# Attention scores: one product a bank, from rows spread by DMA, with minus the maximum among its contraction rows

**Profile.** How to read it: one execution, slowest core, us unless ns; L and a number is a source line. 1 busy time by engine, 2 the same in 40 slices (tenths; PEclk the granted TensorE clock), 3 DMA queues, 4 the chain that set the end, 5 groups by cost and what they waited for, 6 DMA issues and landing times. The chain is left out here.

```text
span 691.3 us, 12564 instructions
## 1 busy us (share of the span) xinstructions
PE 473.0 (68%) x3966; PEld 360.7 (52%) x3967; DVE 459.5 (66%) x885; ACT 252.2 (36%) x475; POOL 283.0 (41%) x329
## 2 busy tenths in 40 slices
PE   0014442458999999999998377995199999999000
PEld 0013342345676676766765265764178888887000
DVE  7999957847586595865952478766057777776133
ACT  0212224122553635536355165676034444443000
POOL 0199984355353543535422203877001111111475
PEclk9997767658999999999999787999579999999555
DMA  6200002030303213032030220587522222221254
GB/s 156 68 1 1 0 0 73 0 97 2 100 2 99 55 47 99 0 99 67 32 99 1 65 62 1 180 246 244 185 74 77 77 78 78 78 76 39 83 159 137
DMA packets 38506, 52.45 MB, mean 76 GB/s; under 512 B 5616, under 2 KB 31856, under 8 KB 37968
## 3 DMA queue, kind: packets, MB, share of 16 engines
q1 hardware_dynamic: 33392, 36.52, 19.2%
q0 software_dynamic: 5088, 15.60, 6.9%
HBM read 27.07 MB, written 16.65 MB: 63 GB/s over the span
## 5 line engine op out<-in xcount | busy, mean ns | idle before, releaser
L758 DVE TENSOR_REDUCE at_cm<-at_ps 128x2 f32<-128x512 f32 (+1 forms) x96 | 60.4, 683 | 50.4 <-PE at_ps L937 49.7
L410 PE MATMUL s_ps<-s_a_re,s_zc 128*32 128x64 f32 x512 | 24.4, 290 | 78.7 <-DVE s_a_re L305 56.2
L1660 POOL DMA_DIRECT2D y_scratch<-ex_y x39 | 21.1, 540 | 134.2 <-DVE ex_y L1778 134.2
L648 POOL TENSOR_SCALAR_AFFINE_SELECT at_pt<-at_pt 128x512 f32<-128x512 f32 x64 | 43.0, 682 | 59.4 <-ACT at_pt L686 57.3
L686 ACT ACTIVATE at_pt<-at_ps 128x512 f32<-128x512 f32 x96 | 55.9, 600 | 20.3 <-PE at_ps L963 17.8
L1700 PE MATMUL ex_ps<-w_all,ex_h_hi 128*128 x156 | 59.3, 414 | 0.4 <-issue 0.4
L631 POOL TENSOR_TENSOR at_m<-at_qk,at_rope 128x256 f32<-128x256 f32 x32 | 33.7, 1075 | 62.2 <-DVE at_qk L766 62.2
L410 PEld LDWEIGHTS s_ps<-s_a_re,s_zc 128*32 128x32 f32 x512 | 17.4, 156 | 79.8 <-issue 79.8
L1683 PE MATMUL ex_ps<-w_all,ex_x_hi 128*128 x156 | 50.8, 407 | 1.2 <-DVE ex_x_lo L1753 0.8
L1736 ACT CAST ex_h_hi<-ex_ps 128x512 fp32r<-128x512 f32 x39 | 22.8, 585 | 74.7 <-PE ex_ps L1690 74.7
L1763 DVE TENSOR_TENSOR ex_hb<-ex_ps,shared_place 128x512 f32<-128x512 f32 x39 | 27.0, 692 | 29.9 <-PE ex_ps L1690 16.0
(11 more groups left out here) (258 smaller groups left out, 1433.1 us busy)
## 6 DMA issues: line engine op xcount, KB each, us to landing
ro_wst<-in_rw SPq DMA_DIRECT2D x16, 512.0 KB, 4.1
slots_scratch<-at_zero SPq DMA_DIRECT2D x8, 640.0 KB, 3.6
ex_xin<-slots_scratch SPq DMA_DIRECT2D x39, 128.0 KB, 2.2
y_scratch<-ex_y POOLq DMA_DIRECT2D x39, 128.0 KB, 2.2
at_km<-at_ka SPq DMA_DIRECT2D x32, 128.0 KB, 2.5
at_qm<-at_qc SPq DMA_DIRECT2D x32, 128.0 KB, 2.6
shared_place<-in_b_all POOLq DMA_DIRECT2D x1, 2048.0 KB, 7.5
out<-h_all SPq DMA_DIRECT2D x16, 128.0 KB, 1.8
```

Of the source, the lines that this page charges most:

```text
L410: last = pe.matmul(ps[half][32 * j:32 * j + 32, 64 * q:64 * q + 64], zc[half][:, 4 * q + j, :], a[half][:, 4 * q + j].rearrange("p b l -> ...
L648: g.affine_select(out=d, in_=d, compare_op=ALU.is_ge, fill=0.0, base=0, pattern=[[0, 4], [1, P]], channel_multiplier=-1).then_inc(msk_g, 1)
L758: v.tensor_reduce(dst, ps[:, SCORE + u % 4].rearrange("p (h k) -> p h k", h=4 if c == 0 else 2), AX_X, ALU.max).then_inc(mx_v, 1)
```

**Starting point.**

| quantity | value |
|---|---|
| time, median of 3 runs (lowest, highest) | 694.98 us (693.63, 695.33) |
| the profiled execution: its time, its span | 692.94 us, 691.3 us |
| granted TensorE clock over the span | 0.877 |
| stretch 251.9 to 280.4 us, one attention step of 28.5 us: busy PE, DVE, ACT, POOL | 27.72, 20.32, 13.65, 12.28 us |
| the same stretch: granted clock, DMA share, GB/s | 1.00, 0.23, 60 |
| attention, 150 to 384 us: busy PE, DVE, ACT, POOL | 218.90, 152.64, 106.00, 94.38 us |

**Task.**

```python
qkv = layernorm(h) @ W_attn.T + b_attn          # 8 sequences of 256 tokens, C = 256
q, k, v = split(qkv, 3, axis=2)                 # to 16 heads of 16
q, k = rope(q, k)
scores = einsum('bhqd,bhkd->bhqk', q, k) / sqrt(16)
w = softmax(where(causal, scores, -inf), axis=-1)
h = h + einsum('bhqk,bhkd->bhqd', w, v) @ W_o.T + b_o
```

**Change tried.** The scores of a pair of heads now come from one product. In `kp`, 64 rows a head hold high k, high k, low k (16 rows each) and ones; in `qp`, the matching rows hold low q, high q, high q, then the high and low part of minus the maximum, then zeros. `kp` (two heads on 128 partitions) and `qp` (zeros in the rows of the other head) are filled by 8 DMAs each a step; the two maximum rows of each head by 4 DMAs in the same step in which they are used, between the copy of `cz` and the scores. `km` is filled by 8 DMAs of 16 partitions instead of 4 of 32. k is staged and transposed once, not twice; `cz` is f32 now. TensorE's order changes: the transposes of the maximum come ahead of the output projection, `heads(0)` ahead of `scores(0)`; on ScalarE `copy_k(0)` comes ahead of `exponentials(0)`.

```diff
--- before.py
+++ after.py
...
-        st_ka = sb("at_st_ka", [P, NT, NH, 2, HS])
-        st_kb = sb("at_st_kb", [P, NT, NH, 2, HS])
+        st_k = sb("at_st_k", [P, NT, NH, 2, HS])
         qc = sb("at_qc", [P, NG, SEQ], F32R)
-        ka = [sb(f"at_ka{i}", [P, NG, SEQ], F32R) for i in range(2)]
-        kb = [sb(f"at_kb{i}", [P, NG, SEQ], F32R) for i in range(2)]
-        qm = [sb(f"at_qm{i}", [P, NG, 4, SEQ], F32R) for i in range(2)]
+        kc = sb("at_kc", [P, NG, SEQ], F32R)
+        kp = [sb(f"at_kp{i}", [P, PAIRS, SEQ], F32R) for i in range(2)]
+        qp = [sb(f"at_qp{i}", [P, PAIRS, 2, SEQ], F32R) for i in range(2)]
         km = sb("at_km", [P, NG, 4, SEQ], F32R)
         cm = sb("at_cm", [P, NT, NH])
-        cb = sb("at_cb", [P, NT, 2, NH], BF16)
-        cz = sb("at_cz", [P, SEQ], BF16)
+        cb = sb("at_cb", [P, NT, 2, NH])
+        cz = sb("at_cz", [2 * NH, SEQ], F32R)
...
-            eng.tensor_tensor(st_q[:, t, :, 1, :].bitcast(F32R), m1[:, t, 0:NH, :], st_q[:, t, :, 0, :],
+            eng.tensor_tensor(st_q[:, t, :, 0, :].bitcast(F32R), m1[:, t, 0:NH, :], st_q[:, t, :, 1, :],
                               ALU.subtract).then_inc(st_lo[t], 1)
-            eng.tensor_tensor(st_kb[:, t, :, 0, :].bitcast(F32R), m1[:, t, NH:, :], st_ka[:, t, :, 0, :],
+            eng.tensor_tensor(st_k[:, t, :, 1, :].bitcast(F32R), m1[:, t, NH:, :], st_k[:, t, :, 0, :],
...
+                if back:
+                    sp.wait_ge(cz_a, b + 1)
+                    for e in range(2):
+                        for c in range(2):
+                            sp.dma_start(qp[par][bass.ds(64 * e + MAX_ROW + c, 1), :, e, :].bitcast(F32),
+                                         cz[NH * c + e:NH * c + NH:2].bitcast(F32)).then_inc(max_in, 16)
                 if not front:
                     return
                 f, new = b + 1, 1 - par
-                for copied, count, out, src, landed in ((hd_k, 4, km, ka[new], km_in), (hd_q, 2, qm[new], qc, qm_in)):
-                    sp.wait_ge(copied, count * f + count)
-                    if isinstance(b, int) and copied is hd_q:
-                        sp.wait_ge(masks, f + 2)
-                    for j in range(4):
-                        rows = slice(32 * j, 32 * j + 32)
-                        sp.dma_start(out[rows, :, j, :].bitcast(F32), src[rows].bitcast(F32)).then_inc(landed, 16)
+                if isinstance(b, int):
+                    sp.wait_ge(masks, 2 * f + 3)
+                sp.wait_ge(hd_k, 2 * f + 2)
+                for j in range(4):
+                    for copy in range(2):
+                        sp.dma_start(km[bass.ds(32 * j + HS * copy, HS), :, j, :].bitcast(F32),
+                                     kc[bass.ds(32 * j, HS)].bitcast(F32)).then_inc(km_in, 16)
+                pairs = kp[new][:].rearrange("p (n i) s -> p n i s", i=2)
+                for j in range(4):
+                    row, i = 64 * (j % 2), j // 2
+                    sp.dma_start(pairs[bass.ds(row, HS), :, i].bitcast(F32),
+                                 kc[bass.ds(32 * j, HS)].bitcast(F32)).then_inc(kp_in, 16)
+                    sp.dma_start(pairs[bass.ds(row + HS, 2 * HS), :, i].bitcast(F32),
+                                 kc[bass.ds(32 * j, 2 * HS)].bitcast(F32)).then_inc(kp_in, 16)
+                sp.wait_ge(hd_q, 2 * f + 2)
+                pairs = qp[new][:].rearrange("p (n i) e s -> p n i e s", i=2)
+                for j in range(4):
+                    row, i, e = 64 * (j % 2), j // 2, j % 2
+                    sp.dma_start(pairs[bass.ds(row, 2 * HS), :, i, e].bitcast(F32),
+                                 qc[bass.ds(32 * j, 2 * HS)].bitcast(F32)).then_inc(qm_in, 16)
+                    sp.dma_start(pairs[bass.ds(row + 2 * HS, HS), :, i, e].bitcast(F32),
+                                 qc[bass.ds(32 * j + HS, HS)].bitcast(F32)).then_inc(qm_in, 16)
...
-            g.memset(cz[:], 0.0).then_inc(prep, 1)
             g.memset(zero[:], 0.0).then_inc(prep, 1)
-            g.memset(st_kb[:, :, :, 1, :], 0.0).then_inc(prep, 1)
...
-                        g.memset(qm[1 - par][:].bitcast(F32), 0.0).then_inc(masks, 1)
+                        g.memset(kp[1 - par][:].bitcast(F32), 1.0).then_inc(masks, 1)
+                        g.memset(qp[1 - par][:].bitcast(F32), 0.0).then_inc(masks, 1)
...
-                    act.copy(st_q[:, t, :, 0, :].bitcast(F32R), q).then_inc(st_hi, 1)
-                    act.copy(st_ka[:, t].bitcast(F32R), k.unsqueeze(2).to_broadcast([P, NH, 2, HS])).then_inc(st_hi, 1)
+                    act.copy(st_q[:, t, :, 1, :].bitcast(F32R), q).then_inc(st_hi, 1)
+                    act.copy(st_k[:, t, :, 0, :].bitcast(F32R), k).then_inc(st_hi, 1)
                 def copy_k(t):
-                    for i, dst in ((1, ka[new]), (2, kb[new])):
-                        act.wait_ge(hd_ps, 6 * f + 3 * t + i + 1)
-                        act.copy(dst[:, :, t * P:(t + 1) * P],
-                                 ps[:, WORK + i].rearrange("p (g t) -> p g t", g=NG)).then_inc(hd_k, 1)
+                    act.wait_ge(hd_ps, 4 * f + 2 * t + 2)
+                    act.copy(kc[:, :, t * P:(t + 1) * P],
+                             ps[:, WORK + (0 if t else 2)].rearrange("p (g t) -> p g t", g=NG)).then_inc(hd_k, 1)
...
-                    act.copy(cz[0:32, :], ps[0:32, PV_BANK, 0:P].bitcast(BF16)).then_inc(cz_a, 1)
+                    act.copy(cz[:], ps[0:2 * NH, PV_BANK, 0:SEQ]).then_inc(cz_a, 1)
+                if front:
+                    copy_k(0)
+                if back:
                     exponentials(0)
                 if front:
-                    copy_k(0)
...
-                    v.tensor_scalar(cb[:, :, 0, :], cm[:], -1.0, None, ALU.mult).then_inc(cb_v, 1)
+                    v.tensor_scalar(cb[:, :, 0, :].bitcast(F32R), cm[:], -1.0, None, ALU.mult).then_inc(cb_v, 1)
                     v.wait_ge(cb_v, 2 * b + 1)
-                    v.scalar_tensor_tensor(out=cb[:, :, 1, :], in0=cm[:], scalar=-1.0, in1=cb[:, :, 0, :],
-                                           op0=ALU.mult, op1=ALU.subtract).then_inc(cb_v, 1)
+                    v.scalar_tensor_tensor(out=cb[:, :, 1, :].bitcast(F32R), in0=cm[:], scalar=-1.0,
+                                           in1=cb[:, :, 0, :], op0=ALU.mult, op1=ALU.subtract).then_inc(cb_v, 1)
...
-                    for i, st in enumerate((st_q, st_ka, st_kb)):
+                    for st, bank in ((st_q, t), (st_k, 0 if t else 2)):
                         if t == 0:
-                            if i == 0:
+                            if bank == 0:
                                 pe.wait_ge(v_v, NT * f + 2)
-                            elif i == 1:
-                                wait_reuse(pe, o_v, z + 1)
                             else:
                                 pe.wait_ge(qk_v, NT * f + 2)
-                        elif i == 0:
+                        elif bank == 1:
+                            wait_reuse(pe, o_v, z + 1)
+                        else:
                             pe.wait_ge(hd_q, 2 * f + 1)
-                        else:
-                            pe.wait_ge(hd_k, 4 * f + i)
                         for n in range(NG):
-                            last = pe.transpose(ps[:, WORK + i, n * P:(n + 1) * P],
+                            last = pe.transpose(ps[:, WORK + bank, n * P:(n + 1) * P],
                                                 st[:, t, 4 * n:4 * n + 4].rearrange("p h c d -> p (h c d)"), idn[:])
...
-                        keys = slice(0, P) if c < 2 else slice(P, SEQ)
-                        x = qm[par][:, n, 2 * c:2 * c + 2, :] if c < 2 else qm[par][:, n, :, P:SEQ]
-                        heads_ = (2 * c, 2 * c + 1) if c < 2 else range(4)
-                        width = SEQ if c < 2 else P
-                        for i, j in enumerate(heads_):
-                            pe.matmul(out[:, i * width:(i + 1) * width], selb[:, 4 * n + j, :],
-                                      cz[:, SEQ - width:SEQ], start=i == 0, stop=False, skip_group_check=True)
-                        pe.matmul(out, ka[par][:, n, keys], x, start=False, stop=False, skip_group_check=True)
-                        pe.matmul(out, kb[par][:, n, keys], x, start=False, stop=True,
-                                  skip_group_check=True).then_inc(sc_ps, 1)
+                        if c < 2:
+                            last = pe.matmul(out, kp[par][:, 2 * n + c, 0:P], qp[par][:, 2 * n + c],
+                                             start=True, stop=True)
+                        else:
+                            for i in range(2):
+                                last = pe.matmul(out[:, i * SEQ:(i + 1) * SEQ], kp[par][:, 2 * n + i, P:SEQ],
+                                                 qp[par][:, 2 * n + i, :, P:SEQ], start=True, stop=True)
+                        last.then_inc(sc_ps, 1)
...
-                    pe.wait_ge(hd_k, 4 * b + 4)
```

(61 more changed lines are left out.)

**Effect.** New time over old: 1.0635, so slower.

The changed kernel took 738.67 us (median of 4 runs, 735.20 to 739.75) against 694.31 us of the kernel before on the same chip: a ratio of 1.0635, 95% interval 1.0597 to 1.0673. It is slower by 6.4%. The forecast was 726 us with a range of 704 to 744.

The account below looks back on a forecast made before the run. A chain through ScalarE and the DMA queue was to bound the step at about 32.4 us, 3.9 more; seven periods give 27 us, the ends 2, the clock 2, on 694.31 us: 726 us, range 704 to 744.

Parts of the forecast that it names:

- the clock's term: TensorE, idle 4 us and more before each step's first product, may run some products at the lower clock: 2 us in all.
- the two ends: Outside the seven step periods, the two ends of the attention were to add 2 us.
- TensorE alone would lose some 6 us a step, but a chain through ScalarE and the queue lies just behind: In each step, TensorE's removed work would save some 6 us, but the chain through ScalarE and DMA queue prevents it.
- Four transfers between the copy of the maximum and the first score: Between copy of `cz` and first score, four issues at 0.5 us plus 2.2 us: 4.2 us, where 0.5 passed.
- Faster scores give back 1.8 us: In the scores, exponentials no longer wait for TensorE and a copy of k goes: together about 1.8 us back.
- 8 issues instead of 4 make `km` land 1.8 to 2 us later: After the copies of k, filling `km` takes 7.0 us, not 5.2: another 1.8 to 2 us a step.
- VectorE sets the pace up to the maximum's parts, and nothing changes there: From step start to the maximum's parts, 13.8 us, VectorE sets the pace, so the change adds nothing.
- If small transfers issue in 0.3 us, the time is 687 us: Rival: small transfers issue in 0.3 us or less, `km` lands in time; step near 27.5 us; faster given 8%.

**Why the direction was right and the clock's term was too small.**

The main cause: the change moved work from TensorE, whose work no longer sets the step, into transfers between SBUF tiles on the chain that does, and the waits for them also cost TensorE its clock. A step went from 28.62 to 33.88 us. With `km` filled by 4 transfers instead of 8 the kernel took 709.7 us instead of 738.7; with the maximum added by TensorE's products instead of 4 row transfers 718.6 us; with both 686.8 us, against 693.1 us of the kernel before. The two groups of transfers and the clock that falls in their waits are the whole loss.

The forecast was 27 us for seven steps, 2 for the two ends and 2 for the clock, 31 in all. The spans of the two profiles differ by 46.8 us (the medians by 44.4). Of the seven steps, the parts that hold the transfers and the scores make 27.2 us, as forecast; the part from the first maxima product to the copy of `cz` makes 11.3 us, where nothing was put in but the clock's 2; the ends make 8.3 us. Its steps one by one:

- **TensorE alone would lose some 6 us a step, but a chain through ScalarE and the queue lies just behind.** The chain was right, the size was not. TensorE's busy time fell from 27.8 to 24.6 us in a step, 3.2 us, part of it at the lower clock, while the step grew by 5.26 us. TensorE also did not work quite without a pause before: it waited 0.54 us for `cz` and 0.22 us for `km` in the step read. With `km` by 4 transfers and the maximum by products, a step was 27.03 us: 1.6 us below the kernel before for 3.4 us less busy TensorE. In that step the stretch up to the copy of `cz` took 14.3 us as before, and TensorE waited 0.8 us for `km`.
- **Four transfers between the copy of the maximum and the first score: 4.2 us where 0.5 passed.** The duration was right: 4.49 us against 0.50. The four issues took 2.78 us, 0.64 each at the median, for 8 KB each; 0.5 each had been taken. But part of these 4 us is filled: TensorE does the output projection and the transposes of q and k in them, so that without the transfers the first score came only 2.24 us earlier.
- **Faster scores give back 1.8 us.** The stretch behind the first score lost 2.74 us. ScalarE's exponentials do run back to back (1.57 us for three) and copies of k are gone, but a copy of k and the transposes were also moved out of this stretch into the one ahead. What both stretches together show is 10.45 us instead of 9.20, 1.25 more where 1.9 was forecast; with the transfers left out and the clock at 1.00 they took 8.05 us, 1.15 less than before. So both terms were too large as net effects, and their errors partly cancelled; that is luck.
- **8 issues instead of 4 make `km` land 1.8 to 2 us later.** Right, 2.26 us: 5.18 us for 8 issues of 64 KB, where 4 of 128 KB took 2.56. With 4 issues and the same bytes the wait for `km` fell from 4.1 us to 1.3 to 1.6 us. The 0.55 us an issue was a little low, the median is 0.60 us for 64 and for 128 KB, 0.64 from start to start. The Trainium skill, "DMA: Bandwidth & Descriptors", section "Issuing engines are not separate DMA queues", calls the sequencer's time to start a DMA usually small beside the DMA itself. For one transfer the trace has 0.60 us beside 2.6 us from issue to landing; for eight in a row the issues took 5.18 us, longer than a landing, because they follow one another.
- **VectorE sets the pace up to the maximum's parts, and nothing changes there; the lower clock costs 2 us in all.** This step failed. After a wait of 4.1 us TensorE was granted 0.58 for 4.04 us (1.2 GHz for most of it), and VectorE, which reads each bank as it is done, waited with it: it was busy for 2.21 us of these 4.04, against 3.18 of 4.06 with filler products in the wait. The stretch took 15.97 us instead of 14.22, 1.75 more; over the two profiles it is 11.3 us in seven steps and 1.9 in the last, 13.2 us where 2 were put in. With filler products in the wait the clock stayed at 1.00 and the stretch was back at 14.4 us, under the same transfers. The Trainium skill, "TensorE: Matmul & The Clock Gate", section "HAM oscillation — how this bites in real kernels", tells of a matmul kernel that waits for its next DMA in every round and so starts every round at the lower clock. The trace agrees: the first 4 us behind each of the eight waits, 4.0 us and longer, had 0.50 to 0.61. With `km` by 4 transfers, where the waits are 1.3 to 1.6 us, only two of the seven steps behind the first had a low clock there (0.57 and 0.61).
- **The two ends cost 2 us.** Too small as well: 3.9 us up to the first maxima product and 4.4 us behind the last, 8.3. In the last step the row transfers cost the same as in the others (4.57 us from the copy of `cz` to the first score, 0.51 before), and the clock 1.9 us. With `km` by 4 transfers the first maxima product came 0.4 us later than before, not 3.9.
- **If small transfers issue in 0.3 us, the time is 687 us.** That condition didn't hold, the issues took 0.60 to 0.64 us. Removing the same delays by other means gave 686.8 us. The agreement to a microsecond is in part luck: TensorE still had the 32 products of the maximum to do in that kernel, and a step was 27.0 us, not 27.5.

What stays open: why the clock falls after one wait and not after another of about the same length. With `km` by 4 transfers the first 4 us of the maxima had 1.00 after a wait of 1.59 us and 0.57 after one of 1.30 us. TensorE had been busy for 2.80 us of the 4.5 us ahead of the first of these and for 2.46 ahead of the second, but in another step 2.42 went with 1.00.

**What to carry to other kernels.**

Before moving work from a busy engine into DMA, count the issues on the chain: here each transfer between SBUF tiles cost 0.60 to 0.64 us of the issuing queue whether it moved 8, 64 or 128 KB, and those of 64 and 128 KB landed 2.6 us after their issue, so fewer and taller transfers (32 partitions from a layout that already has the target's order) were worth 29 us. Add to each new wait of TensorE what the clock takes after it: look at the granted clock of the stretch behind a similar wait, and ask which engine reads TensorE's results there. And when the busiest engine gets less to do, work out the second chain first: with the delays of the transfers gone, 3.4 us less of TensorE's time a step bought 1.6.

**What the runs showed of the hardware that was not expected.**

- The time of an issue on SyncE's queue hardly depended on the size between SBUF tiles: medians of 0.641 us for 8 KB (into one partition), 0.597 us for 64 KB and 0.598 us for 128 KB. It did depend on something else: 640 KB to DRAM took 0.43 us and 128 KB from DRAM 0.33 us. What makes this difference is not shown.

```profile
L601 SPq DMA_DIRECT2D at_km<-at_kc x64: 588/597/1342, 148.3 to 394.8; - x64
```

```profile
L591 SPq DMA_DIRECT2D at_qp<-at_cz x32: 621/641/772, 170.3 to 412.9; - x32
```

```profile
L1668 SPq DMA_DIRECT2D ex_xin<-slots_scratch x37: 328/333/433, 545.2 to 667.1; - x37
```

  These are three answers on lines of the changed kernel (min/median/max ns).
- Work that computes nothing made a kernel faster: 18 filler products a step, 729.7 us against 738.7, as they kept the granted clock at 1.00 over the wait. Where one wait was filled, the clock fell after the next one in three steps of the six behind the first.
